# Reordering the regions of the first layer's experts, with two batches combined beside the last one, and norms of the second layer centered by ScalarE

**Trace summary.** How to read it: one execution, slowest core, us unless ns; L and a number is a source line. 1 busy time by engine, 2 the same in 40 slices (tenths; PEclk the granted TensorE clock), 3 DMA queues, 4 the chain that set the end, 5 groups by cost and what they waited for, 6 DMA issues and landing times. The chain is left out here.

```text
span 2646.7 us, 30806 instructions
## 1 busy us (share of the span) xinstructions
PE 2274.2 (86%) x10163; PEld 1637.2 (62%) x10164; DVE 1177.4 (44%) x1882; ACT 744.1 (28%) x1284; POOL 740.8 (28%) x616
## 2 busy tenths in 40 slices
PE   6995999898999999999999999999458760999970
PEld 4672333347787788988878989887325440566640
DVE  3333777657554444343554433444357741111114
ACT  4221555513322222222232222222112220121111
POOL 0002667544124421111222211122344414000016
PEclk8996999998999999999999999999777765999995
DMA  6537577151326513132233221322242226312115
GB/s 254 207 144 228 147 223 214 51 163 52 144 89 237 217 64 135 74 118 90 90 138 117 84 106 63 138 81 98 80 159 91 87 85 237 151 67 67 63 66 184
DMA packets 105385, 337.72 MB, mean 128 GB/s; under 512 B 10177, under 2 KB 10561, under 8 KB 89089
## 3 DMA queue, kind: packets, MB, share of 16 engines
q1 hardware_dynamic: 79072, 253.31, 28.3%
q0 software_dynamic: 18736, 64.50, 6.6%
q10 hardware_dynamic: 7504, 19.01, 1.8%
HBM read 240.62 MB, written 96.03 MB: 127 GB/s over the span
## 5 line engine op out<-in xcount | busy, mean ns | idle before, releaser
L1337 POOL TENSOR_TENSOR e_w_lo<-e_w_raw,e_w_hi 128x512 fp32r<-128x512 f32 x192 | 261.4, 1362 | 943.2 <-ACT e_w_hi L1535 943.1
L1386 PE MATMUL e_h<-e_x_hi,e_w_hi 128*128 128x512 f32 (+1 forms) x1024 | 362.1, 354 | 18.6 <-ACT e_branch_g_raw L1527 13.5
L1388 PE MATMUL e_h<-e_x_hi,e_w_lo 128*128 128x512 f32 (+1 forms) x1024 | 360.1, 352 | 0.0
L1387 PE MATMUL e_h<-e_x_lo,e_w_hi 128*128 128x512 f32 (+1 forms) x1024 | 359.9, 352 | 0.0
L1647 DVE CAST e_g_hi<-e_g_raw 128x640 fp32r<-128x640 f32 (+1 forms) x192 | 92.0, 479 | 572.7 <-ACT e_g_raw L1527 572.0
L1425 PE MATMUL e_y<-e_w_hi,e_g_hi 128*128 128x512 f32 x832 | 329.0, 395 | 0.0
L1426 PE MATMUL e_y<-e_w_lo,e_g_hi 128*128 128x512 f32 x832 | 324.7, 390 | 0.0
L1427 PE MATMUL e_y<-e_w_hi,e_g_lo 128*128 128x512 f32 x832 | 324.3, 390 | 0.0
L1527 ACT ACTIVATE e_g_raw<-e_h,e_b_sb 128x512 f32<-128x512 f32 (+1 forms) x256 | 155.7, 608 | 446.1 <-PE e_h L1388 437.2
L1535 ACT ACTIVATE e_w_hi<-e_w_raw 128x512 fp32r<-128x512 f32 x192 | 121.3, 632 | 371.2 <-PE e_y L1427 366.3
L1386 PEld LDWEIGHTS e_h<-e_x_hi,e_w_hi 128*128 128x128 f32 x1024 | 193.9, 189 | 48.4 <-ACT e_branch_g_raw L1527 11.9
(11 more groups left out here) (275 smaller groups left out, 3159.7 us busy)
## 6 DMA issues: line engine op xcount, KB each, us to landing
e_w_raw<-in_w SPq DMA_DIRECT2D x96, 1024.0 KB, 6.8
dispatch<-zero_rows POOLq DMA_DIRECT2D x19, 1024.0 KB, 10.7
qk_parts<-a_parts SPq DMA_DIRECT2D x16, 1024.0 KB, 4.3
a_stacks<-qk_parts SPq DMA_DIRECT2D x32, 512.0 KB, 8.2
wmod_sb<-in_wmod SPq DMA_DIRECT2D x12, 1024.0 KB, 8.2
ctx_t<-dispatch SPq DMA_DIRECT2D x8, 1280.0 KB, 7.9
expert_out<-ctx_t ACTq DMA_DIRECT2D x8, 1280.0 KB, 8.3
e_x<-dispatch SPq DMA_DIRECT2D x39, 256.0 KB, 2.6
```

What stands on the lines that cost most here:

```text
L1337: pool.tensor_tensor(w2l[:, c % 2, :], w2_raw[:, c // GROUP % 2, c % GROUP, :], w2h[:, c % 2, :].bitcast(F32), ALU.subtract).then_inc(w2_s ...
L1386: pe.matmul(out, wh[:, c, :], xh[:, c, rows], start=(c == 0), stop=False)
L1387: pe.matmul(out, wh[:, c, :], xl[:, c, rows], start=False, stop=False)
L1388: mm = pe.matmul(out, wl[:, c, :], xh[:, c, rows], start=False, stop=(c == KC - 1))
```

**Starting point.**

- median of 3 runs: 2656.15 us (2651.24 to 2657.97)
- profiled execution, its own time: 2648.67 us
- span of that execution: 2646.7 us, mean granted TensorE clock 0.920
- PE, PEld busy: 2274.2 us (86%), 1637.2 us (62%)
- DVE, ACT, POOL busy: 1177.4 us (44%), 744.1 us (28%), 740.8 us (28%)

**Task.**

```python
def layer0_ffn(xt):                       # 2048 tokens, E = 8 experts, top 2, cap = 320 rows per expert and choice
    probs = softmax(xt @ gate_w);  top_p, top_i = top_k(probs, 2)
    for k in range(2):                    # rows beyond cap are dropped
        y  = gelu(buf @ w1[e] + b1[e]) @ w2[e] + b2[e] + gelu(buf @ wd[e]) @ wu[e]
        out += y[token's row] * keep * top_p[:, k]
    sh = gelu(xt @ sw1 + sb1) @ sw2 + sb2 + gelu(xt @ swd) @ swu     # the shared expert
    return out + 0.2 * sh

x = x + ga0 * attention0(mod(layernorm(x)));  x = x + gb0 * layer0_ffn(mod(layernorm(x)))
x = x + ga1 * attention1(mod(layernorm(x)));  x = x + gb1 * layer1_ffn(mod(layernorm(x)))
# attention1: scores = h^T h over channels, softmax, context; layer1_ffn: 8 gated experts, top 2
```

**Change tried.** One region of the shared expert (batch 3) moves behind the eight experts, and is the last region of the stage. Beside its steps the batches 0 and 1 are gathered, combined, gated, added to the residual, and their norm's statistics are taken, with scale and bias columns kept for the next stage. Scattering, which needs to end before the first expert, one region earlier than it was, does two token tiles at each of the first eight steps of region 2, through a ring of eight slots instead of four, half of them loaded in region 1. In the second attention's stage batches 2 and 3 are gathered one batch earlier, batch loops are written out, and both norms are centered by ScalarE with scale and bias columns instead of by VectorE. The core of the diff (waits renumbered elsewhere are left out):

```diff
+SHARED_FIRST = B - 1
+EARLY = 2
...
+        late_rows = [late[:, 10 + i, :] for i in range(4)]
+        spare_rows = [wproj[:, i, :] for i in range(4)]
+        scatter = Scatter(k, "e0_scatter", late_rows + spare_rows, h_rows, routing, k.dispatch)
...
+        early_shared = [norm.h[:, :, :], x_raw[:, 0:TB, :], norm.h[:, :, :]]
+        early_rows = [late_rows, spare_rows]
+        FIRST, LAST = SHARED_FIRST, B + E - 1
...
+        def loops(eng, body):
             body(0, 0, 4, (0, 4))
-            ...
-            body(B - 1, 0, 4, (1, 5))
-            with eng.Fori(B, B + E - 1) as v:
-                body(v, v - (B - 1), 5, (v - (B - 2), 5))
-            body(B + E - 1, E, 5, None)
+            body(1, 0, 4, (0, 4))
+            body(2, 0, 4, (1, 5))
+            with eng.Fori(FIRST, LAST - 1) as v:
+                body(v, v - (FIRST - 1), 5, (v - (FIRST - 2), 5))
+            body(LAST - 1, E, 5, (0, 4))
+            body(LAST, 0, 4, None)
...   # SyncE, at group g of four steps
+                        if g == (3 if isinstance(v, int) and v == 2 else 1) and after:
+                            sp.wait_ge(xt_split, splits(v) + tiles)
+                            if isinstance(v, int) and v == 2:
                                 scatter.wait_done(sp)
                             load_x(v + 1, after[1])
-                        if isinstance(v, int) and v == 2:
-                            for t in range(GROUP * g, GROUP * (g + 1)):
+                        if isinstance(v, int) and v == 1 and g == 2:
+                            for t in range(8):
                                 scatter.load(sp, t)
+                        if isinstance(v, int) and v == 2 and g == 1:
+                            for t in range(8, NT):
+                                scatter.load(sp, t)
+                        if isinstance(v, int) and v == LAST and g == 1:
+                            load_early()
...   # GpSimd
+                def gather(t):
+                    if t == 0:
+                        pool.wait_ge(y_stored, 16 * LAST)
+                    if t >= TB:
+                        pool.wait_ge(early_second, t - TB + 1)
+                    for c in range(2):
+                        pool.indirect_dma_start(out=early_rows[c][t % TB], ..., in_=k.expert_out, ...)
+                def gate(t):
+                    ...
+                    pool.tensor_tensor(delta, delta, norm.mod[:, t // TB, :], ALU.mult).then_inc(early_gated, 1)
                 def body(v, w, tiles, after):
                     for c in range(FC):
-                        if isinstance(v, int) and v == 2:
-                            pool.wait_ge(rows_done, 1)
-                            scatter.scatter(pool, c)
                         pool.wait_ge(w2_hi, FC * v + c + 1)
                         pool.tensor_tensor(w2l[:, c % 2, :], ..., ALU.subtract).then_inc(w2_split, 1)
+                        if isinstance(v, int) and v == 2 and c < NT // 2:
+                            pool.wait_ge(rows_done, 1)
+                            scatter.scatter(pool, 2 * c)
+                            scatter.scatter(pool, 2 * c + 1)
+                        if isinstance(v, int) and v == LAST:
+                            if 2 <= c < 2 + EARLY * TB:
+                                gather(c - 2)
+                            if 6 <= c < 6 + EARLY * TB:
+                                gate(c - 6)
...   # ScalarE in the last region
+                            for c in range(FC):
+                                step(c // 8, c % 8, used)
+                                if 4 <= c < 4 + EARLY * TB:
+                                    first_product(c - 4)
+                            act.wait_ge(early_var, EARLY * TB)
+                            act.activation(early_sds[:, :], early_mean_var[:, :, 1], ACT.Sqrt, ...)
...   # VectorE in the last region
+                    if v == LAST:
+                        if 5 <= a < 5 + EARLY * TB:
+                            early_sums(a - 5)          # second row's product, shared expert's rows
+                        if 8 <= a < 8 + EARLY * TB:
+                            early_residual(a - 8)      # add, bn_stats, bn_aggr
...   # second attention: GpSimd
-                combine.gather(pool, 0)
-                norm1.gate(pool, 0)
                 norm1.scale(pool, 0)
+                combine.gather(pool, EARLY)
+                for b in range(B):
+                    if b + 1 < B:
+                        if b + 1 >= EARLY:
+                            norm1.gate(pool, b + 1)
+                        norm1.scale(pool, b + 1)
+                    if EARLY < b + 2 < B:
+                        combine.gather(pool, b + 2)
+                    norm2.scale(pool, b)
...   # ScalarE
-                combine.first_products(act, 0)
-                norm1.root(act, 0)
+                norm1.center_by_columns(act, 0)
                 take_turned(0)
                 exponentials(0)
+                for b in range(B):
+                    if not last and b + 1 >= EARLY:
                         combine.first_products(act, b + 1)
                     ...
                     if not last:
-                        norm1.root(act, b + 1)
+                        if b + 1 >= EARLY:
+                            norm1.root(act, b + 1)
+                        for n in range(4):
+                            wait_full(act, "scores", n, b)
+                        norm1.center_by_columns(act, b + 1)
                         take_turned(b + 1)
                     norm2.root(act, b)
+                    ...
+                    norm2.center_by_columns(act, b)
                     if not last:
                         exponentials(b + 1)
...   # VectorE
                 def front(b):
-                    combine.sum(dve, b)
-                    norm1.add(dve, b)
-                    norm1.statistics(dve, b)
-                    norm1.center(dve, b)
+                    if b >= EARLY:
+                        combine.sum(dve, b)
+                        norm1.add(dve, b)
+                        norm1.statistics(dve, b)
+                        norm1.columns(dve, b)
                     norm1.shift(dve, b)
```

More of the change, by code:

```diff
@@ L42, in tile_of @@
     return flat(buf[:, bass.ds(index, 1), :])
[L45 to L49, removed]
 def wait_alone(eng, sem, value, passed):
@@ L67, in __init__ @@
         self.eps = self.sb("eps", [P, 1])
+        self.early_scale, self.early_bias = (self.sb(f"early_{n}", [P, EARLY * TB]) for n in ("scale", "bias"))
         self.mod_rows = nc.dram_tensor("mod_rows", (2, 6, B, D), F32, kind="Internal").ap()
@@ L781, in count, with count_x @@
         return TB * (self.before + b) + tiles
+    def count_x(self, b, tiles=0):
+        return self.count(b - self.early, tiles)
     def load_gate(self, eng, b):
-        eng.wait_ge(self.gated, self.count(b))
+        eng.wait_ge(self.gated, self.count_x(b))
         eng.dma_start(self.mod[:, 0, :], self.k.mod_tile(*self.which[0], b)).then_inc(self.gate_loaded, 16)
@@ L823, in root @@
     def root(self, act, b):
-        act.wait_ge(self.var_done, self.count(b, TB))
+        act.wait_ge(self.var_done, self.count_x(b, TB))
         act.activation(self.sd[:, :], self.mean_var[:, :, 1], ACT.Sqrt, bias=self.k.eps[:, 0:1]).then_inc(self.sd_done, 1)
[L827 to L834, removed]
     def columns(self, dve, b):
-        dve.wait_ge(self.sd_done, self.before + b + 1)
+        dve.wait_ge(self.sd_done, self.before + b - self.early + 1)
         dve.wait_ge(self.centered, self.count(b))
         dve.reciprocal(self.rstd[:, :], self.sd[:, :]).then_inc(self.rstd_done, 1)
-        dve.wait_ge(self.rstd_done, self.before + b + 1)
+        dve.wait_ge(self.rstd_done, self.before + b - self.early + 1)
         dve.scalar_tensor_tensor(out=self.bias[:, :], in0=self.mean_var[:, :, 0], scalar=-1.0, in1=self.rstd[:, :],
@@ L932, with __init__ @@
 class Scatter:
[L935 to L945, removed]
+    def __init__(self, k, name, slots, h_rows, routing, dispatch):
+        self.slots, self.ring, self.h_rows, self.routing, self.dispatch = slots, len(slots), h_rows, routing, dispatch
+        self.loaded = [k.sem(f"{name}_loaded{i}") for i in range(self.ring)]
+        self.scattered = [k.sem(f"{name}_done{i}") for i in range(self.ring)]
     def load(self, eng, t):
-        if t >= self.RING:
-            eng.wait_ge(self.scattered[t % self.RING], 16 * 2 * self.uses(t))
-        eng.dma_start(self.h[:, t % self.RING, :], self.h_rows(t // TB, t % TB)).then_inc(self.loaded[t % self.RING], 16)
+        if t >= self.ring:
+            eng.wait_ge(self.scattered[t % self.ring], 32 * (t // self.ring))
+        eng.dma_start(self.slots[t % self.ring], self.h_rows(t // TB, t % TB)).then_inc(self.loaded[t % self.ring], 16)
     def scatter(self, pool, t):
-        pool.wait_ge(self.loaded[t % self.RING], 16 * (self.uses(t) + 1))
+        pool.wait_ge(self.loaded[t % self.ring], 16 * (t // self.ring + 1))
```

(124 more changed lines are left out.)

98 lines of the change are left out of this document (57 added, 41 removed).

**Forecast.** It attacked TensorE standing still at the second layer's start, with added work beside a full TensorE. Removing 54 us (27 and 27) and adding 7 (4 and 3) nets 47 us, so 2609 us, range 2588 to 2634.

**Outcome.** New time over old: 0.9853, so faster.

The changed kernel takes 2610.06 us (median of 4 runs, 2608.46 to 2615.73) where the kernel before took 2653.69 us in the same comparison (2646.85 to 2657.97). The ratio is 0.9853, with a 95% interval of 0.9815 to 0.989: about 1.5% faster. The profiled execution took 2608.46 us, with a span of 2606.8 us and a mean granted clock of 0.928 (0.920 before).

A forecast was written before the change was run, and what follows sets the result against it.

The forecast's parts named there:

- First term: Second layer's start: of TensorE's 47.2 us wait for the first batch's normalized rows about 20 stay, so 27 us go.
- Second term: Second layer, later batches: TensorE's 29.6 us of waits for VectorE to free context banks nearly vanish; 27 us counted.
- Added, 4 us for the packed scatters: Region 2: scatters overrun GpSimd's step by 0.9 us and nearly fill DMA engines, so weight loads may be late: 4 us.
- Added, 3 us of stalls in the last region: Last region: two gathers, a gate and a subtraction make about 5.3 us per step on GpSimd, costing 3 us.
- The slower way: Squeezed scatters delay weight loads, gather chain stalls TensorE some 4 us in sixteen last-region steps: about 2670 us; slower 0.06.

**Why the prediction was right.**

The prediction was 2609 us, and 2610.06 was measured. The side and the mechanism were right; the closeness of the number also owes something to the base. The prediction subtracted 47 us from 2656; the medians of the comparison differ by 43.6 us (2653.69 to 2610.06), and the spans of the two profiled executions by 39.9. In the account below 2.4 us more were removed than forecast and 10.4 us more added, so that the times agree within about 1 us is luck.

The main cause is that batches 0 and 1 are combined beside the moved region. With that work alone put back into the second attention, the kernel took 2640.59 us, only 0.35% under the kernel before. Of those 30 us, 29.9 are the wait of TensorE ahead of the first batch, which grew from 21.0 to 50.9 us, and 7.2 the distance from the start of the first batch to that of the second; 8.7 go the other way, since the last region has no stall then. The smaller parts balance.

**First term, 27 us off TensorE's wait ahead of batch 0: right.** It fell from 47.2 to 21.0 us, by 26.2. The estimate that about 20 us of stage change, load, centering, scaling and shift would stay held.

**Second term, 27 us from nearly all waits for free context banks: near in total, only partly for its reason.** Those waits fell by 17.8 us, from 29.6 to 11.8, not to nearly nothing. The distances between the starts of the batches fell by 20.1, 4.4 and 5.7 us, together 30.2; that this comes near 27 is in part luck. The prediction credited all of batch 1's gain to its missing combine; with the combine put back, 12.9 of its 20.1 us stayed won, where a wait of VectorE of 11.9 us for gathered rows is gone. The likely reason, argued and not tested alone, is that the load of the second layer's weights no longer waits for the first batch and so starts ahead of those gathers, which then landed in a median of 12.7 us instead of 21.3. The centering on ScalarE, which the prediction counted among the reasons for batches 2 and 3, is worth 1.8 us over three batches: with VectorE centering again the distances were 39.15, 55.09 and 54.09 us against 38.70, 54.69 and 53.15.

**Added, 4 us for the packed scatters: right in size, by luck in part.** Region 2, which has the scatters, grew from 94.96 to 98.99 us. The prediction reckoned that GpSimd would overrun the step by 0.9 us in eight steps, which makes 7 us, and that scatters packed on nearly full DMA engines would delay weights; how 4 us follow from the two it does not say. No wait of TensorE in that region is for a DMA, and the DMA share of its first half is 0.79, where it was 0.82 before. TensorE's new waits are four short ones, 2.4 us in all, for GpSimd's low parts of the weights. So GpSimd's lag is visible and delayed weights are not. Of the other 1.6 us about 0.4 may be the turning of a fifth tile of rows, which the region now has to do (a shared region with it took 95.32 us before); the rest is named by no wait.

**Added, 3 us of stalls in the last region: too small, 8.7 us measured (101.71 against 93.00 without the extra work).** The prediction summed GpSimd's instructions per step, found 5.3 us against a step of 5.44, and treated the engines as independent; its 3 us follow from no row. What fails is the independence, as VectorE's instructions stretch beside GpSimd's: a cast on VectorE that takes 0.41 us alone took 2.76 us beside two instructions of GpSimd. The weights that it splits came late, and TensorE waited 4.7 us for them in two waits. Behind the longer one, of 3.3 us, the granted clock was 0.50, its lower level of 1.2 GHz, for 5.8 us, after 1.00 ahead of it. Against the region without the gate products TensorE was idle for 4.8 us more, and its products took 3.9 us more. With the eight gate products of GpSimd left out and all other early work kept, the region took 92.99 us. "SBUF — State Buffer" in the Trainium skill, section "SBUF: two separate sides", says that GpSimd and, in some of its instructions, VectorE use a shared pair of memory ports, which the one that starts first holds as an exclusive lock for its whole instruction; the trace agrees, with the cast ending 0.30 us after GpSimd's second instruction.

**Not foreseen: the last expert, 94.42 to 101.40 us.** It has to turn the rows of another region now, as every expert ahead of it does (one with about as many products took 96.43 us, so some 2 us are due to that), and TensorE pauses for 5 us at its start. With the load of those rows issued half a region later the expert took 98.44 us and the pause was 2.2 us, in one execution. So 3 us are due to that load on full DMA engines. The cause of the other 2 us stays open; late instructions behind a jump were only supposed. "Runtime: NRT & Kernel Launch" in the Trainium skill, section "Instruction fetch mechanics", says that a taken branch out of the fetched window has to wait for its instructions by DMA; no run here shows that this is what the pause consists of.

**The slower way that it named did not come.** Held-back weights and a stall of 4 us in each of sixteen steps would have made 2670 us. The early chain cost 8.7 us in all and the scatters 4.

In sum 56.4 us were removed (26.2 and 30.2) where 54 were forecast, and 17.4 us added where 7 were: 4.0 in the region with the scatters, 6.4 in the moved region against the same region before (which also had rows to turn for the next one), and 7.0 in the last expert. The error of the sum is in what the additional work costs beside a full TensorE.

**What to carry to other kernels.**

Work at the head of a stage that leaves TensorE idle can be taken beside the last stretch of the stage in front, if a part of that stretch does not depend on it; reordering independent regions makes that place. Price the moved work by the engines that it shares memory with, not by idle time per engine: here eight products on GpSimd, 1.3 us each, cost TensorE 8.7 us through VectorE, while VectorE's and ScalarE's own additional work cost nothing that the trace shows. Here, in a stage that waits for a chain of engines, moving an operation to another engine (the centering) was worth 1.8 us over three batches, though VectorE spends 26.7 us on it in that stage.

**What the runs showed of the hardware.**

- Instructions of VectorE stretch beside GpSimd: a 128x512 cast took 2.76 us instead of 0.41, and a product with a sum 2.16 us instead of 0.75. With the gate products gone VectorE finished 73 instructions in 44.75 us of 50 where it had finished 64 in 48.08.
- TensorE lost more than the pause itself in two places; it had run at 1.00 ahead of each. After the 5 us pause in the last expert the granted clock was 0.66 over the next 5 us, with 15 matmuls in them, where 23 fit in the 5 us that followed at 1.00. After the pause of 3.3 us in the moved region it was 0.50 over 5.8 us, with 14. After one of 1.3 us there, it stayed at 1.00.
- Eight indirect gathers (128 rows of 2 KB each) landed in a median of 6.0 us ahead of the first batch of the kernel before, and of 21.3 us for its second batch, where a load of 5.5 MB of weights was under way.
